# Transposing the softmaxed keys and queries on TensorE instead of with DMA, and loading the context a second time with rows on partitions

### What does this kernel compute?

```python
def xattn(q, k, v, Wq, Wk, Wv, Wo, bo, g):      # q = layernorm(x), k = v = ctx
    qh = jnp.einsum('bcn,oc->bon', q, Wq).reshape(b, 8, 64, -1)
    kh = jnp.einsum('bcn,oc->bon', k, Wk).reshape(b, 8, 64, -1)
    vh = jnp.einsum('bcn,oc->bon', v, Wv).reshape(b, 8, 64, -1)
    qh = softmax(qh, axis=-2) * 64 ** -0.5
    kh = softmax(kh, axis=-1)
    context = jnp.einsum('bhdn,bhen->bhde', kh, vh)
    out = jnp.einsum('bhde,bhdn->bhen', context, qh).reshape(b, 512, -1)
    out = jnp.einsum('bcn,oc->bon', out, Wo) + bo[None, :, None]
    norm = jnp.maximum(jnp.sqrt(jnp.sum(out * out, axis=1, keepdims=True)), 1e-12)
    return out / norm * g * 16

x = x + xattn(layernorm(x), ctx, ctx, ...)
x = x + moe(layernorm(x))       # gate over 8 experts, top 2, rank 64: x @ A[e].T @ B[e].T
```

### What was edited?

The context is loaded a second time from an input `ctxt` that the host lays out with positions on partitions, in two halves of 8 tiles that land as float32 in the space of `kx`; ScalarE and VectorE split it. The exponentials of the keys stay float32 and are turned by TensorE, four tiles of 128 x 128 at a time (`k_turn`, 16 groups for a batch), into one bank of PSUM; ScalarE and VectorE make the halves from that bank. The split queries are turned by TensorE as float16, eight tiles at a time (`q_turn`, 16 groups for a batch), into one bank, and ScalarE copies them out (`q_place`). GpSimd makes the low half of M in place of VectorE. The program orders of all engines are rearranged around this. No DMA transpose is left.

```diff
-            def turn_ctx(a, f):
-                sp.wait_ge(ctx_split, a.at(2, 2))
-                if f:
-
-                    sp.wait_ge(o_ready, f.at(8, 8))
+            def load_ct(a, half):
+                if half:
+                    sp.wait_ge(ct_lo, a.at(2, 1))
                 else:
-                    sp.wait_ge(first_split, NB - 1)
-                sp.sem_inc(ct_free, 1)
-                for c in range(CC):
-                    for h in (HI, LO):
-                        sp.dma_start_transpose(ct[:, h, :, c * P:(c + 1) * P], opnd[:, h, c, :]).then_inc(ct_in, 16)
-
-            def turn_k(a, j):
-
-                sp.wait_ge(kx_hi, a.at(4, j + 1))
-                sp.sem_inc(kt_go, 1)
-                sp.dma_start_transpose(kt[:, j, HI, :, :], kx[:, HI, :]).then_inc(kt_in[HI], 16)
-                sp.wait_ge(kx_lo, a.at(4, j + 1))
-                sp.sem_inc(kt_go, 1)
-                sp.dma_start_transpose(kt[:, j, LO, :, :], kx[:, LO, :]).then_inc(kt_in[LO], 16)
-
-            def turn_q(a, s):
-                sp.wait_ge(qs_lo, a.at(8, s + 1))
-                sp.sem_inc(q_go, 1)
-                sp.dma_start_transpose(qn_blocks[:, 16 * s:16 * s + 16, :], kx[:, s % 2, :]).then_inc(q_in[s % 2], 16)
+                    sp.wait_ge(qt_ready, Turn(a.reg, a.off - 1).at(16, 16))
+                sp.dma_start(ct_raw, ctxt[a.index, :, 8 * half:8 * half + 8, :]).then_inc(ct_in[half], 16)
...
+                for k in range(4):
+                    if f:
+                        store(f, k)
+                    if k:
+                        load_xt(a, f, k - 1)
                 load_xt(a, f, 3)
+                if more:
+                    load_ct(a.next, 0)
...
+                        if s == 6:
+                            pool.wait_ge(m_hi, a.at(1, 1))
+                            nc.gpsimd.tensor_tensor(mm[:, LO, :, :], mf, mm[:, HI, :, :],
+                                                    ALU.subtract).then_inc(m_split, 1)
...
+            def k_high(a, g):
+                j, q = g // 4, g % 4
+                act.wait_ge(kt_ready, a.at(16, g + 1))
+                nc.scalar.activation(kt[:, j, HI, 4 * q:4 * q + 4, :],
+                                     ps[:, KT_BANK, :].rearrange("p (n d) -> p n d", n=4), ACT.Copy,
+                                     scale=S_K).then_inc(kt_hi, 1)
+            def ct_high(a, f, half):
+                act.wait_ge(ct_in[half], a.at(16, 16))
+                if f:
+                    act.wait_ge(o_ready, f.at(8, 8))
+                nc.scalar.activation(ct[:, HI, 8 * half:8 * half + 8, :], ct_raw.rearrange("p (n c) -> p n c", n=8),
+                                     ACT.Copy, scale=S_C).then_inc(ct_hi, 1)
...
                 if s >= 2:
-                    act.wait_ge(q_in[s % 2], a.at(64, 16 * (s // 2)))
...
+                    act.wait_ge(qt_ready, a.at(16, 2 * (s - 1)))
+                elif s == 0:
+                    act.wait_ge(ct_lo, a.at(2, 2))
                 nc.scalar.activation(qs[:, s % 2, :, HI, :], ke[:, (s % 4) * 2:(s % 4) * 2 + 2, :],
                                      ACT.Copy).then_inc(qs_hi, 1)
+            def q_place(a, s, t):
+                act.wait_ge(qt_ready, a.at(16, 2 * s + t + 1))
+                nc.scalar.activation(qn_blocks[:, 16 * s + 8 * t:16 * s + 8 * t + 8, :],
+                                     ps[:, QT_BANK, :].bitcast(F16).rearrange("p (b m) -> p b m", m=P),
+                                     ACT.Copy).then_inc(qt_done, 1)
...
+                    if s >= 3:
+                        q_place(a, s - 3, 0)
                     q_exponent(a, s)
+                    if s >= 3:
+                        q_place(a, s - 3, 1)
                     q_high(a, s - 1)
                 for p in range(PAIRS + 2 if a else 0):
                     if p < PAIRS:
                         sum_squares(a, p)
+                    if p < 3:
+                        q_place(a, PAIRS - 3 + p, 0)
+                        q_place(a, PAIRS - 3 + p, 1)
                     if p == 0:
                         q_high(a, PAIRS - 1)
...
+            def ct_low(a, half):
+                dve.wait_ge(ct_hi, a.at(2, half + 1))
+                low(ct[:, LO, 8 * half:8 * half + 8, :], ct_raw.rearrange("p (n c) -> p n c", n=8), S_C,
+                    ct[:, HI, 8 * half:8 * half + 8, :]).then_inc(ct_lo, 1)
+            def k_low(a, g):
+                j, q = g // 4, g % 4
+                dve.wait_ge(kt_hi, a.at(16, g + 1))
+                low(kt[:, j, LO, 4 * q:4 * q + 4, :], ps[:, KT_BANK, :].rearrange("p (n d) -> p n d", n=4), S_K,
+                    kt[:, j, HI, 4 * q:4 * q + 4, :]).then_inc(kt_lo, 1)
...
+                    for g in ((), (), (), (0, 1, 2, 3), (4,), (5, 6), (7,), (8,))[p]:
+                        k_low(a, g)
...
-            def k_pair(a, f, p):
+            pe.wait_ge(consts, 16)
+            def k_pair(a, f, p, behind=()):
                 j = p // 2
                 if p == 0 and f:
                     pe.wait_ge(ctx_split, a.at(2, 2))
                         last = mac3(ps[:, K_BANKS[p % 2][q], :], wk[:, HI, c, j * P:(j + 1) * P],
                                     wk[:, LO, c, j * P:(j + 1) * P], opnd[:, HI, c, nb * 512:nb * 512 + 512],
                                     opnd[:, LO, c, nb * 512:nb * 512 + 512], c == 0, c == CC - 1)
-                last.then_inc(k_ready, 1)
+                    if q == 1:
+                        last.then_inc(k_ready, 1)
+                    if q < len(behind):
+                        k_turn(a, behind[q])
+            def k_turn(a, g):
+                j, q = g // 4, g % 4
+                if q == 0:
+                    pe.wait_ge(k_exp, a.at(4, j + 1))
+                if g:
+                    pe.wait_ge(kt_lo, a.at(16, g))
+                for b in range(4):
+                    n = 4 * q + b
+                    last = nc.tensor.transpose(ps[:, KT_BANK, b * P:(b + 1) * P], kraw[:, j % 2, n * P:(n + 1) * P],
+                                               ident[:, :])
+                last.then_inc(kt_ready, 1)
+            def q_turn(a, s, t):
+                if t == 0:
+                    pe.wait_ge(qs_lo, a.at(8, s + 1))
+                if s or t:
+                    pe.wait_ge(qt_done, a.at(16, 2 * s + t))
+                for h in (HI, LO):
+                    for j in range(HC):
+                        last = nc.tensor.transpose(
+                            ps[:, QT_BANK, :].bitcast(F16).rearrange("p (b m) -> p b m", m=P)[:, h * HC + j, :],
+                            qs[:, s % 2, t, h, j * P:(j + 1) * P], ident16[:, :])
+                last.then_inc(qt_ready, 1)
...
-                pe.wait_ge(kt_in[HI], a.at(64, 16 * end))
-                pe.wait_ge(kt_in[LO], a.at(64, 16 * end))
+                    pe.wait_ge(ct_lo, a.at(2, 2))
+                pe.wait_ge(kt_lo, a.at(16, 4 * end))
                 for n in range(NT):
                     for c in range(CC):
                         acc = ps[:, KC_BANK + c, first * P:end * P]
                             k_hi, k_lo = kt[:, first, HI, n, :], kt[:, first, LO, n, :]
                         last = mac3(acc, ct[:, HI, n, c * P:(c + 1) * P], ct[:, LO, n, c * P:(c + 1) * P], k_hi, k_lo,
                                     n == 0, n == NT - 1)
+                    if first == 0 and n % 4 == 3:
+                        k_turn(a, 12 + n // 4)
...
+                if a:
+                    for p in range(PAIRS):
+                        k_pair(a, f, p, ((), (), (), (0, 1), (3,), (4, 5), (6, 7), ())[p])
+                        if f and p < 4:
+                            h_tile(f, None, 8 + p)
+                        if p == 3:
+                            k_turn(a, 2)
+                else:
+                    for i in range(8, 12):
                         h_tile(f, None, i)
...
+                for i in range(4):
+                    if f:
+                        h_tile(f, None, 12 + i)
+                    if a:
+                        k_turn(a, 8 + i)
...
+                    if a and s >= 3:
+                        q_turn(a, s - 3, 0)
                     if f:
                         y_pair(f, s - 2)
+                    if a and s >= 3:
+                        q_turn(a, s - 3, 1)
...
+                    if a and p < 3:
+                        q_turn(a, PAIRS - 3 + p, 0)
                     if f and p < 2:
                         y_pair(f, PAIRS - 2 + p)
+                    if a and p < 3:
+                        q_turn(a, PAIRS - 3 + p, 1)
...
+        "ctxt": np.ascontiguousarray(arr["ctx"].reshape(b, c, n // P, P).transpose(0, 3, 2, 1)),
```

More of the change, by code:

```diff
@@ L35 @@
 HT_BANK = [6, 4]
+KT_BANK = 7
+QT_BANK = 6
 Y_BANK = [5, 4]
@@ L61, in next, with build @@
         return Turn(self.reg, self.off + 1)
-def build(nc, x, xt, ctx, wqT, wkT, wvT, woT, bo, g, gateT, aT, bT, out):
+def build(nc, x, xt, ctx, ctxt, wqT, wkT, wvT, woT, bo, g, gateT, aT, bT, out):
     B, _, CC, N = x.shape
@@ L94, in build @@
```

(153 more changed lines are left out.)

7 lines of the change are left out of this document (removed).

### What does the profiler show before the change?

The page is one execution under the profiler, slowest core; times in us unless marked ns, Lnnn a source line. Parts: engine busy times, 40 slices in busy tenths (PEclk is TensorE's granted clock), DMA queues, the critical chain, the costliest instruction groups (busy, mean ns, idle before and its releaser), DMA issues.

```text
span 2234.2 us, 41412 instructions
## 1 busy us (share of the span) xinstructions
PE 2135.3 (96%) x17264; PEld 1474.5 (66%) x17264; DVE 1685.8 (75%) x2728; ACT 1005.6 (45%) x1393; POOL 1122.8 (50%) x802
## 2 busy tenths in 40 slices
PE   4689999999999999999999999999999999999996
PEld 1455767767576676767767576776757667676774
DVE  5676968778696877968778696877869687796862
ACT  5445344454544445354454534445454444535430
POOL 0075472646537274572637547264663727457262
PEclk8799999999999999999999999999999999999997
DMA  9456575684748567475765748468475856747450
GB/s 301 119 114 133 118 184 106 163 168 103 167 104 194 115 151 153 112 171 114 181 141 130 154 113 184 111 161 170 99 170 104 196 114 152 148 116 172 75 133 38
DMA packets 695691, 315.50 MB, mean 141 GB/s; under 512 B 668880, under 2 KB 669264, under 8 KB 687184
## 3 DMA queue, kind: packets, MB, share of 16 engines
q1 hardware_dynamic: 695504, 312.86, 61.9%
HBM read 111.48 MB, written 33.55 MB: 65 GB/s over the span
## 4 chain that ended last, share of the span: by engine, by line
PE 54%; DVE 29%; ACT 6%; POOL 4%; issue 4%; DMA 2%; SPq 2%; POOLq 0%; DVEq 0%; ACTq 0%
PE ps L871 13%; PE ps L873 13%; PE ps L872 13%; DVE qsum L733 6%; DVE qmx L723 5%; PE ps L919 5%; PE ps L915 4%; PE ps L916 4%; DVE ke L727 4%; ACT ke L461 3%; DVE x2t L744 2%; DVE kx L586 2%; DVE ct_m L843 2%; DMA kq<-kx 2%; POOL ke L355 2%
## 5 line engine op out<-in xcount | busy, mean ns | idle before, releaser
L355 POOL TENSOR_TENSOR ke<-ke,qrcp 128x1024 f32<-128x1024 f32 x128 | 248.6, 1942 | 425.7 <-DVE qrcp L739 425.7
L871 PE MATMUL ps<-kq,ct_m 128*128 128x128 f16 (+1 forms) x1536 | 313.7, 237 | 16.5 <-ACT ke L440 16.5
L461 ACT ACTIVATE ke<-ke 128x1024 f32<-128x1024 f32 x128 | 135.1, 1055 | 420.3 <-DVE ke L727 420.3
L872 PE MATMUL ps<-kq,ct_m 128*128 128x128 f16 (+1 forms) x1536 | 313.7, 237 | 0.0
L873 PE MATMUL ps<-kq,ct_m 128*128 128x128 f16 (+1 forms) x1536 | 312.8, 237 | 0.0
L871 PE MATMUL ps<-xh,wb 128*128 128x256 f16 x1024 | 280.8, 274 | 14.4 <-DVE x2t L744 10.1
L871 PE MATMUL ps<-ct_m,kq 128*128 128x256 f16 x1024 | 279.7, 273 | 2.6 <-DVE ke L770 2.6
L873 PE MATMUL ps<-xh,wb 128*128 128x256 f16 x1024 | 280.4, 274 | 0.0
L872 PE MATMUL ps<-xh,wb 128*128 128x256 f16 x1024 | 280.4, 274 | 0.0
L872 PE MATMUL ps<-ct_m,kq 128*128 128x256 f16 x1024 | 279.8, 273 | 0.0
L873 PE MATMUL ps<-ct_m,kq 128*128 128x256 f16 x1024 | 279.8, 273 | 0.0
(11 more groups left out here) (153 smaller groups left out, 5370.3 us busy)
## 6 DMA issues: line engine op xcount, KB each, us to landing
stage<-in_x SPq DMA_DIRECT2D x32, 1024.0 KB, 5.9
x2t<-in_xt SPq DMA_DIRECT2D x64, 512.0 KB, 4.7
out<-x2t SPq DMA_DIRECT2D x64, 512.0 KB, 5.2
stage<-in_ctx SPq DMA_DIRECT2D x30, 1024.0 KB, 7.0
wb<-in_aT SPq DMA_DIRECT2D x1, 4096.0 KB, 17.5
x2t<-in_bT SPq DMA_DIRECT2D x2, 2048.0 KB, 15.6
kq<-kx SPq DMA_TRANSPOSE x256, 4.4
stage<-in_ctx SPq DMA_DIRECT2D x3, 512.0 KB, 6.1
```

Source lines behind the costliest of these rows:

```text
L355: nc.gpsimd.tensor_tensor(e, e, r, ALU.mult).then_inc(q_nrm, 1)
L461: nc.scalar.activation(two, two, ACT.Exp, scale=1.0 / (S_Z * S_W)).then_inc(q_exp, 1)
L871: nc.tensor.matmul(acc, l_hi, r_hi, start=first, stop=False)
L872: nc.tensor.matmul(acc, l_hi, r_lo, start=False, stop=False)
```

### How fast was the old version?

| | before |
|---|---|
| measured time, median of 3 | 2234.42 us (2232.19 to 2235.67) |
| the profiled execution's own time | 2236.0 us |
| span of the profile | 2234.2 us |
| mean granted TensorE clock | 0.983 |
| PE busy, matmuls | 2135.3 us (96%), 17264 |
| DVE busy | 1685.8 us (75%) |
| ACT busy | 1005.6 us (45%) |
| POOL busy | 1122.8 us (50%) |
| PE waited for ACT `ke` (L440), longest | 23.5 us in 5 waits, 15.8 us |
| PE waited for DVE `opnd` (L586), longest | 18.4 us in 2 waits, 10.7 us |
| PE waited for DVE `ke` (L727), longest | 13.9 us in 2 waits, 12.0 us |
| DMA transposes into `kq` | 256, 4.4 us from issue to landing |
| DMA transposes into `ct_m` | 64, 4.9 us from issue to landing |

### What was expected?

TensorE was taken to bound the kernel in the steady stretch: 2234 us before, plus 227 of transposes and 24 of bank waits, gave 2485 us, with a range of 2445 to 2540.

### What happened to the run time?

New time over old: 1.2285, so slower.

The changed kernel takes 2744.09 us (2743.73 to 2745.53, four runs) against 2233.98 us before: a ratio of 1.2285, 95% interval 1.2263 to 1.2306. It is 510 us slower; 2485 us was forecast.

A forecast was written before the change was run, and what follows sets the result against it.

The forecast's parts named there:

- TensorE sets the end: Steady stretch: TensorE busy 1092.6 of 1100 us; removing DMA transposes beside it saves at most part of 7.4 us idle.
- The transposes are 14.2 us a batch: TensorE's new work per batch: 64 float32 key transposes cost 7.0 us, 128 float16 query transposes 7.2; 227 us over 16 batches.
- The waits for the single banks: TensorE waiting until each transpose kind's one PSUM bank is emptied: 1.5 us a batch, 24 us in all.
- The clock was taken as full: TensorE in the steady stretch: busy at the full granted clock; no term was added for a lower clock.
- ScalarE gains the query copies: ScalarE takes on the query copies, VectorE gains little work; both were to stay below TensorE, with no time added.
- The way to the other side: If a VectorE, DMA-transpose and TensorE chain paces batches, cutting 4.4 us each gives about 2164 us; chance of faster 0.03.

### Why was the prediction wrong?

The direction was right and the size was not: 251 us of slowdown were forecast, with a range up to 2540 us, and 510 were measured (2744.09 against 2233.98 us).

- **TensorE sets the end, and taking away the DMA transposes beside it frees no time of it.** Right for the steady stretch, where it was idle for 7.4 of 1100 us before. At the ends some idle time went: outside the new transposes TensorE idled for 53 us after, against 99 before, and the 15.8 us wait ahead of the first product of keys and context is gone. Even so that product starts at 82.1 us in place of 58.2, behind the new waits of the first batch.
- **The transposes are 14.2 us a batch, 227 us in all.** Right, within 1 us a batch. In the changed kernel four float32 transposes take 0.44 to 0.49 us until the next matmul starts and eight float16 ones 0.46 us, 14.4 to 15.2 us a batch.
- **The waits for the single banks were allowed 1.5 us a batch, 24 us in all, since 1.3 to 2.6 us of matmuls between the groups nearly cover them.** This is the step that failed. TensorE waited 187 us before key groups and 49 us before query groups, 14.8 us a batch. A part of that is the bank itself. With both engines prompt two key groups follow each other 2.07 us apart, of which 1.3 us of matmuls and 0.44 to 0.49 us of transposes cover all but some 0.3 us. With the key copies moved earlier in the programs of ScalarE and VectorE the kernel took 2581.43 us, and 117 us of waits were left before groups of both kinds, nearly five times the allowance. The larger part is where the emptying stands in the programs of ScalarE and VectorE, which was not followed. The first key group of a batch lay ready for 1.3 us while ScalarE idled ahead of a copy of keys that TensorE had not finished; VectorE did three more operations first; and the second split of the context, 1.90 us on one engine and 2.29 us on the other, stood ahead of the fifth group. TensorE stood for 3.75 us and 3.37 us in these two places. Of the 49 us before query groups, 31.8 are waits for ScalarE where two query groups stand side by side in TensorE's program, and 17.6 are waits for GpSimd's low halves ahead of a batch's first group. The Trainium skill ("TensorE: Matmul & The Clock Gate", section "Architectural detail") calls the queues of ScalarE and VectorE strict FIFO; the trace agrees, with the 1.3 us in which ScalarE idled beside work that was ready.
- **The clock was taken as full.** It was before, in the steady stretch, and it did not stay so: a second miss. After the gaps most of the time is at 1.2 GHz in place of 2.4: a stretch of 8 us in which TensorE was busy for 3.85 is followed by 4 us at a granted 0.57, and 512-column matmuls then start 0.43 us apart in place of 0.216. The mean went from 0.983 to 0.961. With matmuls that nobody reads put into the three longest gaps of a batch, the clock was 0.985 and the time 2709.84 us, 34 us less with more work. The traces give the size. Take the matmuls that follow no wait, and add up by how much each starts late against the usual pitch of its shape (0.216 us for 512 columns, 0.109 for 256, 0.056 for 128): 18 us before, 85 us in the changed kernel, 28 us with the gaps filled, and 30 us with the key copies moved earlier and hence shorter gaps. From the 85 us to the last two it is 57 and 55 us, which is what the low clock cost. By the Trainium skill (the same page, section "Terms") the penalty is the time at the lower clock times one less the ratio of the clocks, which with two levels comes to the span times one less the mean clock. That makes an estimate of about (1 - 0.961) x 2744, 107 us, after and (1 - 0.983) x 2234, 38 us, before, so 69 us of growth. The traces agree with it as an upper bound, with their 55 to 57 us: the mean clock also counts the time in which TensorE stood.
- **ScalarE gains the query copies and stays below TensorE.** Right: it is busy for 1338 us against 2454. Its 262 us of copies are hidden but for the 31.8 us of waits named above. With only the queries turned by TensorE the kernel took 2380.13 us, 145 us above before, of which 115 are the transposes and 29 a growth of idle time. With only keys and context changed it took 2617.49 us, 382 us above, of which 113 are the transposes. The loss beyond the transposes is for the most part in the key part.
- **The way to the other side**, a chain through VectorE and DMA transposes that the change would shorten, did not happen: with the DMA transposes of the keys gone, the key and context part alone made the kernel 382 us slower.

The main cause of the 510 us is TensorE's new work and its waits for one PSUM bank that two in-order engines emptied late. The traces of before and after add up to it: 226 us are transposes at their pitch; 190 us are idle time, with 236 us of waits before the new groups and 46 us less elsewhere; 26 us are the ends of the matmuls ahead of waits, since the profile counts a matmul as busy for some 0.16 us beyond its pitch and there are 201 waits in place of 43; and 67 us (85 less 18) are matmuls that start late without a wait, 55 to 57 of them by the low clock that the waits bring.

That the order of the emptying makes a large part of it is shown by a run with the same instructions on the same bank, the copies of the key groups and the context split moved in the programs of ScalarE and VectorE alone. It took 2581.43 us: 163 us less, with 118 us less of waits before key groups and 50 us less of busy time. It is still 347 us slower than before. Its profile has 226 us of transposes and 117 us of waits before them, but 40 us less of idle time elsewhere; 31 us more are the counted ends of matmuls ahead of its 234 waits, and 12 us lie inside the key groups, whose four transposes take 0.49 us more often than 0.44. No order tried brings the kernel near its old time, since the transposes alone hold it 226 us above.

### What carries over to other kernels?

When work moves from a side path onto the engine that is full, its pitch times its count is a floor. Price the buffer that it hands over as well: follow the next use of the buffer back through the program of each engine that must empty it, and add what stands ahead there, waits for later work included. A copy out of a shared bank belongs ahead of everything in the emptying engine's program that waits for work TensorE issues after it. Two groups that share a bank should not stand side by side in TensorE's program: here each such pair cost a wait of 1.4 us. Gaps on TensorE, here of 3.4 to 3.8 us, count more than once where the granted clock falls behind them, so check it in the stretch and not only in the mean.

### What did the runs show of the hardware?

With only keys and context changed the mean clock was lower (0.944) than with the full change (0.961), though that run was 127 us faster. Its key waits were nearly the same (183 against 187 us), and its matmuls that follow no wait start 114 us late in all against 85 us, so the same gaps cost it more time at the low clock. Why was not settled. Float32 transposes of 128 x 128 start 0.11 us apart and float16 ones 0.056 us, so eight float16 tiles take about the time of four float32 ones (0.46 against 0.44 to 0.49 us).
